# The last mixture phase adds tiles 8 to 14 with one-hot matrices on TensorE; skip update on ScalarE; new slots

### What is the reference?

```python
x = x + 0.5 * ffn0(layernorm(x))          # phase 0
x = x + attention0(layernorm(x))          # relu-squared attention, 256 tokens a sequence
x = x + 0.5 * ffn0(layernorm(x))          # phase 1
x = x + 0.5 * ffn1(layernorm(x))          # phase 2
x = x + attention1(layernorm(x))          # causal linear attention
x = x + 0.5 * ffn1(layernorm(x))          # phase 3
return x                                  # x: 8 x 256 x 128, float32

def ffn1(x):                              # ffn0: HIDDEN 256, softmax over the two top scores
    skip = x
    xn = rms_norm(x, norm_scale)
    scores = xn @ w_router.T              # 8 experts
    _, ids = top_k(scores, 2)
    c = take_along_axis(softmax(scores), ids)
    h = einsum('bsd,ehd->bseh', xn, w_up) # HIDDEN 352, value and gate
    val, gate = split(h, 2)
    y = einsum('bseh,edh->bsed', val * silu(gate), w_down)
    return sum(take_along_axis(y, ids[..., None]) * c[..., None]) + skip
```

### Which lines change?

The last part is divided. Its tiles 0 to 7 are stored to a DRAM buffer of their own with 128 rows of zeros behind them, and gathered with positions that are cut off at row 1024, so that a pair whose row lies in a later tile fetches zeros; this gather waits for the first two rounds alone. Its tiles 8 to 14 are not stored. TensorE transposes the block's positions and weights, which go through DRAM and come back to all 128 partitions (4 x 512 columns); VectorE builds seven 128 x 512 matrices from them that hold a weight where a position equals the partition's row and zero elsewhere, between the sixth and the fifteenth slot of the part; TensorE multiplies them with the y tiles in SBUF, accumulating in one PSUM bank; VectorE adds that bank to `x_res`. In all 16 parts the four operations of the skip update go from VectorE to ScalarE. `GATHER`, `COMBINE`, `ATTENTION`, `ROUTE`, `LEAD` and `LOAD_ROWS` have new values (`LAG` has too, but is multiplied by 0 where each group has one block). Declarations of the new semaphores and DRAM tensors are cut below.

```diff
-GATHER = 2
+GATHER = 4
-LOAD_ROWS = 2
-LEAD = 37
-LAG = (4, 13, 6, 13, 5)
-COMBINE = (((7, 9),),
-           ((10, 10),),
-           ((6, 8),),
-           ((6, 9),))
-ATTENTION = (({3: 9, 4: 10, 5: 15, 6: 15, 7: 17, 8: 18, 9: 19, 10: 20, 11: 20, 12: 24, 13: 25, 14: 25, 15: 26},),
+LOAD_ROWS = 3
+LEAD = 31
+LAG = (3, 23, 1, 29, 15)
+COMBINE = (((9, 10),),
+           ((13, 17),),
+           ((8, 8),),
+           ((9, 9),))
+ATTENTION = (({3: 10, 4: 11, 5: 13, 6: 13, 7: 15, 8: 16, 9: 17, 10: 17, 11: 17, 12: 18, 13: 18, 14: 18, 15: 19},),
-             ({3: 9, 4: 11, 5: 14, 6: 14, 7: 16, 8: 17, 9: 17, 10: 17, 11: 18, 12: 18, 13: 20, 14: 20, 15: 21, 16: 21, 17: 22, 18: 25, 19: 25, 20: 27, 21: 28},),
+             ({3: 13, 4: 13, 5: 17, 6: 18, 7: 19, 8: 21, 9: 21, 10: 21, 11: 22, 12: 22, 13: 24, 14: 24, 15: 25, 16: 25, 17: 26, 18: 26, 19: 26, 20: 28, 21: 29},),
-ROUTE = (({"stats": 7, "guess": 10, "root": 11, "norm": 12, "skip": 20, "z": 14, "score": 15, "first": 15, "second": 16, "rank": 18, "assign": 18, "weights": 20, "scatter": 19},),
-         ({"stats": 26, "guess": 27, "root": 28, "norm": 29, "skip": 31, "z": 31, "score": 33, "first": 34, "second": 34, "rank": 35, "assign": 35, "weights": 37, "scatter": 37},),
-         ({"stats": 13, "guess": 17, "root": 17, "norm": 18, "skip": 20, "z": 20, "score": 22, "first": 22, "second": 26, "rank": 27, "assign": 27, "weights": 35, "scatter": 29},),
-         ({"stats": 30, "guess": 30, "root": 31, "norm": 31, "skip": 40, "z": 33, "score": 33, "first": 33, "second": 33, "rank": 35, "assign": 35, "weights": 42, "scatter": 39},))
+ROUTE = (({"stats": 1, "guess": 2, "root": 2, "norm": 2, "skip": 5, "z": 4, "score": 5, "first": 6, "second": 6, "rank": 8, "assign": 8, "weights": 15, "scatter": 16},),
+         ({"stats": 19, "guess": 20, "root": 21, "norm": 22, "skip": 24, "z": 24, "score": 26, "first": 29, "second": 29, "rank": 31, "assign": 31, "weights": 34, "scatter": 31},),
+         ({"stats": 18, "guess": 19, "root": 21, "norm": 21, "skip": 26, "z": 23, "score": 24, "first": 24, "second": 25, "rank": 27, "assign": 27, "weights": 30, "scatter": 31},),
+         ({"stats": 29, "guess": 30, "root": 30, "norm": 31, "skip": 31, "z": 33, "score": 34, "first": 34, "second": 35, "rank": 36, "assign": 36, "weights": 37, "scatter": 38},))
...
+LATE = 8
+LAST = PARTS[-1]
+LATE_AT = START[LAST[0]][LAST[1]] + LATE
+LATE_TILES = TILES[LAST[1]] - LATE
+LATE_T, LATE_STORE, LATE_LOAD = (LATE_AT - LATE + at for at in (-4, 2, 3))
+LATE_MATRIX = [LATE_AT - LATE + at for at in (6, 8, 11, 12, 14, 14, 15)]
+LATE_SUM = {SLOTS - 1: (0, 1), SLOTS: (2, 3), SLOTS + DOWN: tuple(range(4, LATE_TILES))}
...
+        late_cols = sb("late_cols", 4 * TB)
+        late_rows = sb("late_rows", P, rows=4 * TB)
+        late_all = sb("late_all", 4 * NT)
+        late_no = sb("late_no", LATE_TILES + 1)
+        late_m = [sb(f"late_matrix{j}", NT) for j in range(LATE_TILES)]
+        late_m2 = sb("late_matrix_second", NT)
+        early_pos = sb("early_rows_of", 2 * TB, I32)
...
                 for r in range(len(ROUNDS)):
-                    if END_ROUND[r] + STORE - 1 == t:
-                        s, g, a, n = ROUNDS[r]
+                    s, g, a, n = ROUNDS[r]
+                    if (s, g) == LAST and a >= LATE:
+                        continue
+                    if END_ROUND[r] + (STORE if (s, g) != LAST else 3) - 1 == t:
+                        y_to = early_d if (s, g) == LAST else y_d[g]
                         sp.wait_ge(y_done, r + 1)
-                        sp.dma_start(y_d[g][a * P:(a + n) * P, :].rearrange("(t p) d -> p t d", p=P), tiles(ysb[r % 4][:, 0:n * P])).then_inc(y_stored[r % 4], 16)
+                        sp.dma_start(y_to[a * P:(a + n) * P, :].rearrange("(t p) d -> p t d", p=P), tiles(ysb[r % 4][:, 0:n * P])).then_inc(y_stored[r % 4], 16)
                 for r in range(len(ROUNDS)):
                         load_rows(r)
+                if t == LATE_STORE:
+                    sp.wait_ge(late_copied, 1)
+                    sp.dma_start(late_d, late_rows[:, :]).then_inc(late_stored, 16)
+                if t == LATE_LOAD:
+                    sp.wait_ge(late_stored, 16)
+                    sp.dma_start(late_all[:, :], late_d.rearrange("a p -> (a p)").unsqueeze(0).to_broadcast([P, 4 * NT])).then_inc(late_loaded, 16)
                 if t == 32:
                     sp.dma_start(dn1b[:, :], down1b).then_inc(down1_loaded, 16)
+                    sp.dma_start(early_d[LATE * P:, :], zeros[:, 0:P]).then_inc(early_zero, 16)
                 for s, b, o in chains(t):
...
                 c = o - GATHER
+                if (s, g) == LAST:
+                    return
                 if 0 <= c < TB:
...
+            def gather_early(c):
+                s, g = LAST
+                b = GROUPS[g][0]
+                if c == 0:
+                    for r in range(len(ROUNDS)):
+                        if ROUNDS[r][0:2] == LAST and ROUNDS[r][2] < LATE:
+                            pool.wait_ge(y_stored[r % 4], 16 * (r // 4 + 1))
+                    pool.wait_ge(early_zero, 16)
+                    pool.wait_ge(late_ready, 1)
+                    pool.wait_ge(combined, NB * s + b - 1)
+                for k2 in range(2):
+                    at = 2 * c + k2
+                    pool.indirect_dma_start(out=gath[b % 2][:, (TB * k2 + c) * P:(TB * k2 + c + 1) * P], out_offset=None,
+                                            in_=early_d, in_offset=bass.IndirectOffsetOnAxis(ap=early_pos[:, at:at + 1], axis=0),
+                                            bounds_check=(LATE + 1) * P - 1, oob_is_err=False).then_inc(gathered[b][c // 2], 16)
...
                     act.activation(zT[:, :], S[2][:, :], ACT.Copy, scale=wn[:, l:l + 1]).then_inc(s2_free, 1)
+                if o == route_at(s1, b)["skip"] + 1:
+                    act.wait_ge(z_ready, k)
+                    act.wait_ge(skip_ready, k)
+                    for c in range(TB):
+                        last = act.activation(xs(X, b, c * P, P), xs(X, b, c * P, P), ACT.Identity, scale=b_mul[:, c:c + 1], bias=b_add[:, c:c + 1])
+                    last.then_inc(skip_done, 1)
                 if o == route_at(s1, b)["rank"]:
...
                     silu(t)
+                if t == LATE_T:
+                    act.wait_ge(late_T, 1)
+                    act.activation(late_rows[:, :], S[0][0:4 * TB, 0:P], ACT.Copy).then_inc(late_copied, 1)
                 for r in range(len(ROUNDS)):
...
                     dve.wait_ge(combined, NB * s + b + 1)
-                    if s in (1, 3):
+                    if (s, GROUP_OF[s][b]) == LAST:
+                        dve.wait_ge(late_sum, 1)
+                        dve.tensor_tensor(xs(X, b), xs(X, b), S[0][:, :], ALU.add).then_inc(x_done[s], 1)
+                    elif s in (1, 3):
                         dve.memset(spare[:, 0:1], 0.0).then_inc(x_done[s], 1)
...
                 if o == at["skip"]:
+                    after(dve, skip_done, k - 1)
                     dve.tensor_scalar(b_mul[:, :], b_rs[:, 0:TB], 0.5, 1.0, ALU.mult, ALU.add)
-                    link(dve.scalar_tensor_tensor(b_add[:, :], mu, -0.5, b_rs[:, 0:TB], ALU.mult, ALU.mult))
-                    for c in range(TB):
-                        last = dve.tensor_scalar(xs(X, b, c * P, P), xs(X, b, c * P, P), b_mul[:, c:c + 1], b_add[:, c:c + 1], ALU.mult, ALU.add)
-                    last.then_inc(skip_done, 1)
+                    dve.scalar_tensor_tensor(b_add[:, :], mu, -0.5, b_rs[:, 0:TB], ALU.mult, ALU.mult).then_inc(skip_ready, 1)
                 if o == route_at(s1, b)["score"]:
...
                     weights(l, b, k)
+                    if (s1, g) == LAST:
+                        link(dve.tensor_reduce(late_no[:, LATE_TILES:], before_me[:, :].unsqueeze(1), AX.X, ALU.add))
+                        for j in range(LATE_TILES):
+                            last = dve.tensor_scalar(late_no[:, j:j + 1], late_no[:, LATE_TILES:], -1.0, float((LATE + j + 1) * P - 1), ALU.mult, ALU.add)
+                        link(last)
+                        dve.tensor_copy(late_cols[:, 2 * TB:3 * TB], w1[b][:, :])
+                        dve.tensor_copy(late_cols[:, 3 * TB:], w2[b][:, :]).then_inc(late_ready, 1)
+            def late_tile(j):
+                if j == 0:
+                    dve.wait_ge(late_loaded, 16)
+                m = late_m[j][:, :]
+                dve.scalar_tensor_tensor(m, late_all[:, 0:NT], late_no[:, j:j + 1], late_all[:, 2 * NT:3 * NT], ALU.is_equal, ALU.mult)
+                after(dve, late_matrix, j)
+                link(dve.scalar_tensor_tensor(late_m2[:, :], late_all[:, NT:2 * NT], late_no[:, j:j + 1], late_all[:, 3 * NT:], ALU.is_equal, ALU.mult))
+                dve.tensor_tensor(m, m, late_m2[:, :], ALU.add).then_inc(late_matrix, 1)
...
                     dve.tensor_copy(pos[g][:, :], pos_f[:, 0:2 * n]).then_inc(pos_ready, 1)
+                    if (s1, g) == LAST:
```

(33 more changed lines are left out.)

### What did one profiled run look like?

The page is one execution under the profiler, slowest core; times in us unless marked ns, Lnnn a source line. Parts: engine busy times, 40 slices in busy tenths (PEclk is TensorE's granted clock), DMA queues, the critical chain, the costliest instruction groups (busy, mean ns, idle before and its releaser), DMA issues.

```text
span 806.7 us, 15419 instructions
## 1 busy us (share of the span) xinstructions
PE 632.0 (78%) x4528; PEld 575.1 (71%) x4528; DVE 429.0 (53%) x1628; ACT 231.9 (29%) x466; POOL 276.8 (34%) x327
## 2 busy tenths in 40 slices
PE   1387778989979886648769698998798997987880
PEld 1377766968778776548669697897687886977780
DVE  4554462845647365435435383877668666633231
ACT  1033224332424232213213143233242341312220
POOL 2513334052341605160332505316227045051303
PEclk9998898988989987788979899999899899989995
DMA  9456557544546445464756576575464554766641
GB/s 314 160 163 188 166 171 222 175 126 138 176 124 193 131 126 159 120 181 142 208 164 191 137 218 184 161 201 141 132 188 135 158 165 110 227 180 180 171 136 39
DMA packets 114404, 133.16 MB, mean 165 GB/s; under 512 B 10931, under 2 KB 77491, under 8 KB 114070
## 3 DMA queue, kind: packets, MB, share of 16 engines
q1 hardware_dynamic: 106134, 115.39, 49.5%
q0 software_dynamic: 8192, 16.79, 6.8%
HBM read 103.05 MB, written 29.10 MB: 164 GB/s over the span
## 4 chain that ended last, share of the span: by engine, by line
PE 68%; another core or an unknown queue 12%; DVE 7%; issue 6%; ACT 4%; DMA 1%; POOL 1%; SPq 0%; POOLq 0%; DVEq 0%; ACTq 0%
PE up_gate L907 19%; PE up_gate L900 15%; PE y L861 11%; PE side L915 3%; PE y L863 3%; PE side L931 2%; PE side L1015 2%; PE side L981 2%; ACT hidden L501 1%; PE side L926 1%; DVE x_res L641 1%; PE side L997 1%; PE side L989 1%; PE side L960 1%
## 5 line engine op out<-in xcount | busy, mean ns | idle before, releaser
L591 DVE TENSOR_TENSOR hidden<-up_gate,hidden 128x256 f32<-128x256 f32 (+1 forms) x240 | 116.9, 489 | 260.4 <-ACT hidden L501 95.3
L456 POOL DMA_INDIRECT y_rows<-y_dram,rows_of x128 | 128.9, 1007 | 316.5 <-DMA y_dram<-y_tile 282.6
L907 PE MATMUL up_gate<-rows_T,up 128*128 128x128 f32 x1440 | 199.2, 288 | 39.8 <-ACT hidden L501 17.7
L907 PEld LDWEIGHTS up_gate<-rows_T,up 128*128 128x128 f32 x1440 | 183.8, 201 | 53.0 <-issue 26.8
L501 ACT ACTIVATE hidden<-up_gate 128x256 f32<-128x256 f32 (+1 forms) x240 | 104.9, 437 | 365.8 <-PE up_gate L907 142.2
L440 POOL DMA_INDIRECT rows_dram<-rms_out,rows_of x128 | 126.9, 991 | 192.2 <-DVE rows_of L729 150.9
L900 PE MATMUL up_gate<-rows_T,up 128*128 128x128 f32 x960 | 146.7, 302 | 24.7 <-ACT rows_T L506 14.0
L900 PEld LDWEIGHTS up_gate<-rows_T,up 128*128 128x128 f32 x960 | 135.1, 214 | 33.4 <-issue 26.6
L861 PE MATMUL y<-down,hidden 128*128 x480 | 79.8, 291 | 6.3 <-issue 5.7
L861 PE MATMUL y<-down_a,hidden 128*128 x480 | 77.8, 287 | 0.0
L861 PEld LDWEIGHTS y<-down,hidden 128*128 128x128 f32 x480 | 69.4, 208 | 8.3 <-issue 8.1
(11 more groups left out here) (159 smaller groups left out, 616.4 us busy)
## 6 DMA issues: line engine op xcount, KB each, us to landing
up<-in_up SPq DMA_DIRECT2D x120, 352.0 KB
up<-in_up SPq DMA_DIRECT2D x120, 256.0 KB
rows<-rows_dram SPq DMA_DIRECT2D x48, 256.0 KB, 3.7
y_dram<-y_tile SPq DMA_DIRECT2D x48, 256.0 KB, 2.3
rows_dram<-zeros SPq DMA_DIRECT2D x12, 256.0 KB, 4.5
rows<-rows_dram SPq DMA_DIRECT2D x16, 192.0 KB
y_dram<-y_tile SPq DMA_DIRECT2D x16, 192.0 KB
rows_dram<-rms_out,rows_of POOLq DMA_INDIRECT x128
```

The costliest lines, as they stand in the source:

```text
L456: pool.indirect_dma_start(out=gath[b % 2][:, (TB * k2 + c) * P:(TB * k2 + c + 1) * P], out_offset=None, in_=y_d[g], in_offset=bass.Indirec ...
L591: dve.tensor_tensor(h, u, h, ALU.mult).then_inc(mult_done, 1)
L907: last = pe.matmul(U[q % 3][:, c * P:(c + 1) * P], upW[n % RING][:, at + c * P:at + (c + 1) * P], rows_, start=True, stop=True)
```

### How long did it take before?

| of the kernel before | |
| --- | --- |
| time, median of 3 runs | 811.34 us (795.58 to 815.54) |
| the profiled execution, its own time | 808.39 us |
| its span in the trace | 806.7 us |
| PE busy | 632.0 us (78%) |
| DVE busy | 429.0 us (53%) |
| ACT busy | 231.9 us (29%) |
| POOL busy | 276.8 us (34%) |
| mean granted TensorE clock, 250 to 400 us | 0.84 of full speed |
| mean granted TensorE clock, 400 to 600 us | 0.93 of full speed |
| PE busy, 780 to 807 us | 4.25 of 27 us |

### What did the forecast say?

The prediction took a serial chain after TensorE is done to set the time at the end. From 811.3 us it took 8.5 for the end and 3 for the slots, added 1 for the broadcast: about 801 us, range 785 to 813.

### Faster or slower?

Run time went up by 4.0%.

The changed kernel takes 832.42 us (median of 10 executions, 828.92 to 839.17); before took 807.76 us in the same comparison (median of 10, 795.58 to 815.54). The ratio is 1.040, with a 95% interval of 1.035 to 1.046: slower, where about 1% faster was forecast. The profiled execution of the changed kernel was its fastest, 821.2 us with a span of 819.5 us, so differences read from the two traces are smaller than the measured one.

What follows compares the result with a forecast made beforehand.

Steps and rivals of the forecast that it cites:

- the end 8.5 us earlier: Serial chain after TensorE is done: early gathers and late matmuls let the output store issue near 792.5 us instead of 801.
- 3 us of gain from the new slots: Over the in-order engines: new slots change which wait blocks them, estimated at 3 us of gain without a supporting row.
- 1 us lost to the broadcast of positions and weights: Last phase: the 1 MB broadcast of positions and weights costs perhaps 1 us.
- the move of the skip update: Off the end path: 18.1 us leave VectorE and land on ScalarE in front of TensorE's gate banks; taken as even.
- strongest counter-case: All sixteen parts: ScalarE's 64 extra operations and a badly placed scatter stall TensorE 1.5 us each, 825 us; slower given 0.07.
- The first gather: At the end: waits only for tiles 0 to 7, starts 3.5 us plus 0 to 3 us after their copy, at 776 to 779 us.
- the two branches: At the end: second half combinable at 788 to 791 us, VectorE's matrices done near 789 us, so they meet.

### Why was the prediction wrong?

The forecast was 801 us from three terms: the end 8.5 us earlier, 3 us of gain from the new slots, 1 us lost to the broadcast of positions and weights; the move of the skip update was taken as even.

**The step that failed is the slots' 3 us of gain, "an estimate with no row of its own".** With the new slot values alone, and nothing else of the change, the kernel took 1.046 times the time of before (844.95 us beside 814.72 us). With all of the change but the slots it took 0.998 times that time. So the slots cost about 4.6%, and the rest of the change gives back nearly nothing. The forecast had the slots among the causes of a stall only in its strongest counter-case, as a badly placed scatter beside ScalarE's skip operations, 825 us; the kernel with those skip operations and the old slots took 0.998 times the time of before.

**The main cause of the slower time** is what the new slots lay over GpSimd's indirect transfers. While GpSimd issues a row of eight or more of them, at 1.3 us each, signals of TensorE come late: at 603.67 us it took up the router's scores, and VectorE, which waited for nothing else, went on at 611.95 us, 2.3 us after the start of the last transfer. A step of the tile loop, the routing or the attention that is handed from TensorE to another engine and back can take 7 to 9 us there instead of one or two. With 2.3 us behind the last start counted in, these stretches make up 343 us of either kernel. Before, 67 tiles began in them; after, 55. The 12 or so others are done outside, where the traces show 417.9 us in place of 399.0. In the three kernels traced with indirect transfers and the old slots 64 to 70 tiles begin in the stretches, in the three with all or most of the new slots 53 to 55. Proof that the loss needs the indirect transfers is the pair of kernels in which the 256 of them became plain copies of the same size: with the old slots 641.69 us and with the new slots 636.25 us, where the same two tables were 30 us apart the other way. This pair does not separate the late signals from the mere length of the rows, as plain copies shorten them too (0.54 us from one start to the next instead of 1.30). But a tile takes 2.7 us in the shorter rows and 5.1 us in the longer ones, and no silence of TensorE over 4 us is left, so length is not all of it. The forecast gave GpSimd's transfers a price at the end of the kernel, and elsewhere none but the scatter of its counter-case.

**A smaller cost of the new slots, not foreseen either.** They put the combination beside GpSimd's outer products of the second attention. Timeline of the changed kernel, 631 to 635 us:

```profile
631.98 3.11 DVE L703 SCALAR_TENSOR_TENSOR x_res<-y_rows,w_second,x_res 128x128 f32<-128x128 f32 x2
632.82 2.11 POOL L520 TENSOR_TENSOR attention<-attention 128x512 f32<-128x512 f32 x2
```

Two additions take 3.11 us there, and 0.61 us elsewhere. The additions to `x_res` took VectorE 39.3 us before and 50.3 us after, 11.0 us more, and those of 631.98 and 692.88 us stand in the chain that ended last. The Trainium skill's page "GPSIMD Engine Reference", specifications, says that GpSimd's interfaces to SBUF are shared with VectorE, and counts VectorE's instructions with two SBUF inputs among those that contend. These rows agree: both inputs of the addition lie in SBUF. It is not what decides. With the attention row of the old table (and the routing row that goes with it) the additions took 39.1 us again, and the kernel still 1.028 times the time of before, so these collisions are worth about 1.2 points of the loss, with all else that these two rows of the tables move. With plain copies and the new slots they took 47.0 us, and that kernel is 5 us ahead of the old slots.

**The end, 8.5 us earlier.** The gathers did start before the last tile was done, but the gain was much smaller. From the last gate to the issue of the output store, the path of the forecast, it is 17.9 us instead of 19.4, a gain of 1.4 us; to the end of the kernel it is 4.4 us, because GpSimd's closing drain, which ended 3.2 us behind the landing of the output before, no longer comes last. The first gather was to start 3.5 to 6.5 us after the copy of tile 7. It started 9.2 us after it: the store was issued 4.7 us behind the copy in SyncE's order, and the gather began 4.5 us behind the store. Then the copy of the last y tile, for which the late matmuls wait, stood idle for 10.91 us, until 2.2 us after the last early gather was started. The early gather now lies beside TensorE's last products, as the rows of transfers do elsewhere; that it holds up this signal is read from the one trace. The late matmuls behind it ran at the lower clock, 24 of them in 5.18 us. The forecast had the two branches meet, gather and matrices; the seven matrices ended at 806.25 us, and the branch that ended last was the last y tile's, 4 us behind the gathered half.

**Skip update on ScalarE, taken as even.** No run moves it alone. With the old slots, this move and the late tiles together gave 0.998 (0.990 to 1.005), although the end of that kernel was 6.1 us shorter in its trace (19.0 us behind the last gate instead of 25.1). So the skip update and the broadcast may have cost up to some 10 us, by the upper end of the interval, or nothing. ScalarE's busy time rose by 22 us of 819, beside which it is idle for 69% of the span.

**The broadcast, 1 us.** No run isolates it. In the trace of the changed kernel VectorE had no idle time in front of the operations that read it.

**The clock.** The mean granted clock is 0.90 of full speed in the kernels before and after, that is, TensorE goes back and forth between 2.4 and 1.2 GHz; it is 0.99 with plain copies. In the trace of the changed kernel it falls to the lower level at 553 us, at the end of a stretch from 546 us in which ScalarE and VectorE waited for TensorE. The Trainium skill says on its page "TensorE: Matmul & The Clock Gate", in the part on the clock gate, that the clock is released by how busy TensorE has been lately; the traces agree, 0.99 at 89% busy and 0.90 at 78%. TensorE was at the lower level for 159 us before and for 17 us with plain copies, so a part of the 164 us between the two is the clock's. That it follows from the waits is seen in single places, as at 553 us, and was not counted. It does not explain the 12.8 us between the spans of the two profiled executions: 0.903 before and 0.902 after. The other executions of the changed kernel had 0.883 to 0.896 and took 4 to 18 us more than the profiled one; what part the clock has in that was not traced.

**What stays open.** Which of the slot values moves the tiles out of the stretches is known only in part: two rows of the tables carry about 1.2 points, GATHER alone none. Which part of an indirect transfer holds the signals isn't known either; the indirect ones took GpSimd 1.0 us and the plain ones 0.55 us, and only the indirect ones went with late signals. The ends of matmuls are modelled in these traces, so it is not settled whether TensorE's products were late or only their signals; six signals within 0.4 us, for products that follow one another, speak for the signals. The plain copies also leave the rows unsorted, so that later phases choose other experts; the number of tiles, loads and matmuls stays the same (4,528 matmuls in both).

### What carries over to other kernels?

Before slots, orders or overlaps are changed, look where the tiles pass slowly, and lay that beside every engine's timeline: here 67 of 240 tiles took 344 us because GpSimd issued indirect transfers then, though no engine looked overloaded. Waits that end at "remote" on a one-core kernel are a group to be explained first, before any term is given to a new order. And when steps are moved, try to keep hand-overs between TensorE and the other engines out of rows of indirect transfers, or to make the rows shorter; no run here tests either alone. The largest gain in sight in this kernel is there and not in its last 25 us: plain copies, which leave the rows unsorted and so are only a mark, took 164 us less.

### What did the runs show of the hardware?

- Indirect transfers of GpSimd, 64 KB each and 1.3 us apart, go with a kernel that is slower by far more than their own time: GpSimd was busy with them for 256 us in all and with the plain copies for 138 us, and the kernel took 805.31 us with 256 of them, 641.69 us with plain copies in their place, on the same chip.
- Signals of TensorE came late while such a row ran, and then in a burst: six within 0.4 us at 611.93 us. Two such waits ended 2.2 to 2.3 us after the start of the row's last transfer (808.00 to 810.18 us, 609.66 to 611.95 us); others ended while the row still ran.
- A plain copy costs GpSimd 0.55 us, an indirect transfer of the same size 1.0 us.
- VectorE's weighted addition to `x_res`, 351 ns in the median, took up to 2.90 us while GpSimd's products of the second attention ran beside it.
- GpSimd's closing drain can set the end of a kernel: in the kernel before it ended at 806.48 us, 9.6 us behind the start of the last gather and 3.2 us behind the landing of the output.
